# Cross-attention with an int8 layer behind it: scores of one row tile in three PSUM banks, and one accumulator for high and low context

## The edit

The work is put in order by row tiles (56 of them) in place of context tiles. The scores of one row tile against all twelve context tiles stand in three banks (`scores` has two such sets). Their first product, high times high, is made with `multiply_keys`; VectorE takes the maximum over the twelve tiles from it, TensorE turns it and spreads it, and ScalarE copies it into the 97th row of g_lo. `complete_scores` then adds the two other products to the same banks, and the exponential follows, in parts of 1,024 and 512 columns. The probabilities of a row tile go into one accumulator of 97 columns in three products: high times high context, high times low context, low times high context. GpSimd makes all low parts of the probabilities. Smaller work has one bank, one job in a slot. The host now hands in the weights and the context already turned, and the context tiles are padded to 128 columns. G's products for later batches are made in side jobs of the loop.

```diff
-        scores = psum("scores", [128, 2, 512], F32)
-        side = psum("side", [128, 2, 512], F32)
-        pc = psum("pc", [128, 4, 512], F32)
+        scores = psum("scores", [128, 2, NT * 128], F32)
+        pc = psum("pc", [128, 512], F32)
+        side = psum("side", [128, 512], F32)
...
+            def multiply_keys(n):
...
+                    if j == 0:
+                        at_least(pe, exp_done, 2 * (n - 2) + 1)
+                    if j == PART:
+                        at_least(pe, exp_done, 2 * (n - 2) + 2)
...
+                    cols = slice(j * 128, (j + 1) * 128)
+                    mm = pe.matmul(scores[:, n % 2, cols], cT_hi[0:DC, b % 2, cols], g_hi[:, rows_of(n)],
+                                   start=(j % CHUNK == 0), stop=False, skip_group_check=True)
+                mm.then_inc(keys_done, 1)
+
+            def complete_scores(n):
...
+                pe.wait_ge(row_done, n + 1)
+                for j in range(NT):
...
+                    pe.matmul(scores[:, n % 2, cols], cT_lo[:, b % 2, cols], g_hi[:, rows_of(n)], start=False,
+                              stop=False, skip_group_check=True)
+                    mm = pe.matmul(scores[:, n % 2, cols], cT_hi[:, b % 2, cols], g_lo[:, rows_of(n)], start=False,
+                                   stop=True, skip_group_check=True)
...
+            def multiply_rows(n, first, last):
...
+                    at_least(pe, u_scaled, n)
+                for j in range(first, last):
+                    if j == 0:
+                        pe.wait_ge(lo_done, 2 * n + 1)
+                    if j == PART:
+                        pe.wait_ge(lo_done, 2 * n + 2)
+                    cols = slice(j * 128, (j + 1) * 128)
+                    pe.matmul(pc[:, 0:DC + 1], prob_hi[:, n % NPB, cols], cn[0:KP, b % 2, j, 0:DC + 1],
+                              start=(j == 0), stop=False, skip_group_check=True)
+                    pe.matmul(pc[:, 0:DC], prob_hi[:, n % NPB, cols], cn[0:KP, b % 2, j, DC + 1:CN],
+                              start=False, stop=False, skip_group_check=True)
+                    mm = pe.matmul(pc[:, 0:DC + 1], prob_lo[:, n % NPB, cols], cn[0:KP, b % 2, j, 0:DC + 1],
+                                   start=False, stop=(j == NT - 1), skip_group_check=True)
...
+            def slot(n):
+                old, new = 0 <= n - 1 < NS, n + 2 < NS
+                if new:
+                    multiply_keys(n + 2)
+                if n == -2:
+                    first_g(1)
+                if n in SIDE:
+                    side_job(n)
+                if 0 <= n + 1 < NS:
+                    complete_scores(n + 1)
+                cuts = (8, 12) if n in SIDE else (4, 8)
+                if old:
+                    multiply_rows(n - 1, 0, cuts[0])
+                if new:
+                    turn_tile_max(n + 2)
+                if old and cuts[0] < cuts[1]:
+                    multiply_rows(n - 1, cuts[0], cuts[1])
+                if new:
+                    spread_max(n + 2)
+                if old and cuts[1] < NT:
+                    multiply_rows(n - 1, cuts[1], NT)
...
+            def max_of_tiles(n):
+                dve.wait_ge(keys_done, n + 1)
+                dve.tensor_reduce(tile_max[0:KP, :],
+                                  scores[0:KP, n % 2, :].rearrange("p (j c) -> p c j", j=NT), AX.X, ALU.max)\
+                    .then_inc(tile_max_done, 1)
...
+            def prob_low(n, part):
+                cols = slice(0, PART * 128) if part == 0 else slice(PART * 128, NT * 128)
+                pool.wait_ge(exp_done, 2 * n + part + 1)
+                pool.tensor_tensor(prob_lo[:, n % NPB, cols], prob[:, n % NPB, cols], prob_hi[:, n % NPB, cols],
+                                   ALU.subtract).then_inc(lo_done, 1)
```

More of the change, by code:

```diff
@@ L62 @@
 ROUND = 1.5 * 2.0 ** 23
-WARM_UP = 10
-TAIL_WARM = {("ut", 0): 10, ("ut", 1): 5, ("ft", 0): 16}
+WARM_UP = 14
 NFFN = 10
[L68 to L79, removed]
@@ L90 @@
[L90 to L108, removed]
@@ L111 @@
[L111 to L156, removed]
@@ L159 @@
[L159 to L179, removed]
+G_SETS = [(1, 2, 4), (3, 3, 3), (6, 2, 4)]
@@ new lines, in g_jobs, with side_jobs @@
+def g_jobs():
+    jobs = []
+    for first, batches, heads in G_SETS:
+        for h in range(0, H, heads):
+            jobs.append((first, batches, h, min(heads, H - h)))
+    return jobs
+G_JOBS = g_jobs()
+G_UPTO = {first: sum(1 for j in G_JOBS if j[0] <= first) for first, _, _ in G_SETS}
+G_SLOTS = [-2, -1, 0, 1, 2, 3, 10, 11, 12, 15, 19, 24, 25, 26]
+M_SLOTS = [4, 5, 7, 8]
+RHS_SLOT = 18
+M_HEADS = [slice(0, 8, 2), slice(1, 8, 2), slice(8, H, 2), slice(9, H, 2)]
+def side_jobs():
+    at = {}
+    for k, n in enumerate(G_SLOTS):
+        at[n] = ("g", k)
+    for k, n in enumerate(M_SLOTS):
+        at[n] = ("m", k)
+    at[RHS_SLOT] = ("rhs", 0)
+    for b in range(B):
+        at[NR * b + 6] = ("ut", 2 * b)
+        at[NR * b + 9] = ("ut", 2 * b + 1)
+    for p in range(NP):
+        at[2 * NR * p + 14] = ("out", 2 * p)
+        at[2 * NR * p + 17] = ("out", 2 * p + 1)
+        at[2 * NR * p + 21] = ("ft", p)
+        at[2 * NR * p + 22] = ("fm", p)
+    return at
@@ L182, in at_least, with jobs_before @@
+SIDE = side_jobs()
+LAST = NS
+assert len(SIDE) == len(G_SLOTS) + len(M_SLOTS) + 1 + 2 * B + 4 * NP
+ORDER = sorted(SIDE)
+def jobs_before(n):
+    return sum(1 for m in ORDER if m < n)
 def at_least(eng, sem, value):
-    if not isinstance(value, int) or value > 0:
+    if value > 0:
         eng.wait_ge(sem, value)
[L187 to L193, removed]
@@ L196, in use_of, with build @@
[L196 to L204, removed]
+def build(nc, x, x_turned, c_rows, c_cols, wq_t, wk_t, wv_t, w_out, b_out, rhs_t, out):
     with ExitStack() as stack:
@@ new lines, in build, with rows_of, g_target, g_source @@
+        side_full, side_hi, side_free = sem("side_full"), sem("side_hi"), sem("side_free")
+        rhs_step, ffn_step = sem("rhs_step"), sem("ffn_step")
+        rstd2_done, y_done = sem("rstd2_done"), sem("y_done")
+        def rows_of(n):
+            return slice(n * 128, (n + 1) * 128)
+        def g_target(t, k):
+            first, batches, h, heads = G_JOBS[k]
+            return t.rearrange("c (b r) -> c b r", r=ROWS)[:, first:first + batches, h * Q:(h + heads) * Q]
+        def g_source(k):
+            _, batches, _, heads = G_JOBS[k]
+            return side[0:DC, 0:batches * heads * Q].rearrange("c (b r) -> c b r", b=batches)
@@ L370, in build, with m_source, turned_u, width_u @@
+        def m_source():
+            return side[0:DC, 0:4 * D].rearrange("p (h c) -> p h c", h=4)
+        def turned_u(t, k):
+            b, m = k // 2, k % 2
+            return t[:, 0:512, b % 2] if m == 0 else t[:, 512:ROWS, b % 2]
+        def width_u(k):
+            return 512 if k % 2 == 0 else ROWS - 512
+        def g_bank(n):
+            return scores[:, 1, n * 512:(n + 1) * 512] if n < 3 else scores[:, 0, 1024:1536]
         block = stack.enter_context(nc.Block())
-        c_dram = ctx_kv.rearrange("b (p j) d -> b p j d", j=NT)
@@ L403, in _ @@
         def _(pe):
-            def side_bank(s, k):
-                at_least(pe, side_free[k % 2], s.freed(k))
-                return side[:, k % 2]
[L409 to L414, removed]
-                bank = side_bank(s, k)
-                for jj in range(TC):
-                    mm = pe.transpose(bank[0:DC, jj * KP:(jj + 1) * KP], c32[:, n2, c * TC + jj],
-                                      ident[0:KP, 0:KP])
-                mm.then_inc(ct_full, 1)
@@ L421, in make_g @@
-            def make_g(s, k, half):
-                bank = side_bank(s, k)
-                cols = slice((s.t0 + 1) * Q, (s.t0 + 2) * Q)
-                for h in range(HG):
-                    part, head = bank[0:DC, h * Q:(h + 1) * Q], half * HG + h
-                    pe.matmul(part, G_hi[:, head, :], xnT_hi[:, cols], start=True, stop=False)
-                    pe.matmul(part, G_hi[:, head, :], xnT_lo[:, cols], start=False, stop=False)
-                    mm = pe.matmul(part, G_lo[:, head, :], xnT_hi[:, cols], start=False, stop=True)
-                mm.then_inc(g_full, 1)
@@ L599, in turn_weights, with keep_clock_up @@
-            def turn_weights(w, bank, rows, block, i):
-                return pe.transpose(bank[:, i * rows:(i + 1) * rows], w[:, block * 128:(block + 1) * 128],
-                                    ident[0:rows, 0:rows])
+            def keep_clock_up(products):
+                for _ in range(products):
+                    pe.matmul(pc[0:PAIR, 0:PAIR], ones[:, :], ones[:, :], start=True, stop=True)
             def turn_x(p):
                 pe.wait_ge(xn_done, p + 1)
-                bank = scores[:, 0] if p == 0 else pc[:, 0]
+                bank = scores[:, 0, 0:512] if p == 0 else scores[:, 0, 512:1024]
@@ L617, in product_g, with three_products @@
                 if i == 3:
-                    mm.then_inc(w_full, 1)
```

(247 more changed lines are left out.)

918 lines of the change are left out of this document (296 added, 622 removed).

## The computation

```python
# x (8, 56, 128), ctx (8, 1500, 96), 16 heads of 64
def xattn(x, ctx):                       # x is layer-normed
    q, k, v = heads(x @ w_q), heads(ctx @ w_k), heads(ctx @ w_v)
    attn = softmax(einsum('bqhd,bkhd->bhqk', q, k) * 64 ** -0.5)
    return merge(einsum('bhqk,bkhd->bqhd', attn, v)) @ w_out + b_out
x = x + xattn(layernorm(x), ctx)
# rows of layernorm(x) and columns of rhs rounded to int8 by their absolute maxima
x = x + int8_product(layernorm(x), rhs) * lhs_scale * rhs_scale
```

## Where the time went without the edit

| | us |
|---|---|
| time, median of 3 runs | 331.39 (331.32 to 333.8) |
| span of the profiled execution | 329.5 |
| TensorE busy | 308.1 |
| VectorE busy | 242.5 |
| GpSimd busy | 165.0 |
| ScalarE busy | 160.2 |
| first exponential of the second pass starts | 43.9 |
| last exponential starts | 310.5 |

### One profiled run, no edit

How to read it: one execution, slowest core, us unless ns; L and a number is a source line. 1 busy time by engine, 2 the same in 40 slices (tenths; PEclk the granted TensorE clock), 3 DMA queues, 4 the chain that set the end, 5 groups by cost and what they waited for, 6 DMA issues and landing times.

```text
span 329.5 us, 8049 instructions
## 1 busy us (share of the span) xinstructions
PE 308.1 (94%) x2818; PEld 240.7 (73%) x2818; DVE 242.5 (74%) x457; ACT 160.2 (49%) x319; POOL 165.0 (50%) x172
## 2 busy tenths in 40 slices
PE   7399999699999999999899989999899989999995
PEld 6297687478767777768676877687678776778895
DVE  4456978986788676887887687868985879776464
ACT  2148976245554554346544652456345623456510
POOL 4114467565764576445844593457545745442200
PEclk9757999999999999999999999999999999999999
DMA  7510010100010001000010001000000000000000
GB/s 200 153 55 0 3 66 7 70 2 0 3 54 18 4 2 60 12 2 7 10 60 0 0 8 62 0 7 0 0 0 0 0 0 0 0 8 3 2 0 9
DMA packets 3732, 7.30 MB, mean 22 GB/s; under 512 B 232, under 2 KB 2392, under 8 KB 3712
## 3 DMA queue, kind: packets, MB, share of 16 engines
q1 hardware_dynamic: 2288, 5.53, 5.2%
q10 hardware_dynamic: 1424, 1.50, 1.9%
HBM read 6.80 MB, written 0.23 MB: 21 GB/s over the span
## 4 chain that ended last, share of the span: by engine, by line
PE 73%; DVE 14%; issue 6%; DMA 4%; ACT 1%; POOL 0%; SPq 0%; POOLq 0%; DVEq 0%
PE pc L576 14%; PE scores L551 10%; PE scores L552 9%; PE scores L553 9%; PE side L466 9%; PE pc L578 7%; DVE maxes L859 6%; DVE prob_lo L1019 4%; DMA c<-in_ctx 4%; PE side L417 4%; PE side L474 1%; ACT uT_hi L743 1%; PE side L483 1%; DVE uT_lo L893 1%; PE side L495 1%
## 5 line engine op out<-in xcount | busy, mean ns | idle before, releaser
L1128 POOL TENSOR_TENSOR prob_lo<-prob 125x448 f16<-125x448 f32 x118 | 112.8, 964 | 120.6 <-ACT prob L764 120.5
L764 ACT ACTIVATE prob<-scores 125x448 f32<-125x448 f32 x192 | 102.9, 544 | 91.5 <-PE scores L553 88.8
L859 DVE TENSOR_REDUCE maxes<-side 128x1 f32<-128x500 f32 x168 | 110.7, 673 | 12.7 <-PE side L466 8.1
L576 PE MATMUL pc<-cn,prob 125*128 125x193 f16 x672 | 95.7, 247 | 0.0
L578 PE MATMUL pc<-cn,prob_lo 125*128 125x97 f16 x672 | 91.9, 207 | 0.0
L576 PEld LDWEIGHTS pc<-cn,prob 125*128 125x128 bf16 x672 | 65.5, 98 | 8.1 <-issue 2.0
L578 PEld LDWEIGHTS pc<-cn,prob_lo 125*128 125x128 f16 x672 | 65.7, 98 | 7.4
L551 PE MATMUL scores<-g_lo,cT_hi 97*125 (+1 forms) x192 | 69.2, 361 | 0.1
L466 PE MATMUL side<-cT_hi,g_hi 96*128 96x500 f16 x168 | 63.4, 377 | 5.4 <-DVE maxes L859 5.1
L552 PE MATMUL scores<-g_hi,cT_lo 96*125 (+1 forms) x192 | 67.8, 353 | 0.0
L553 PE MATMUL scores<-g_hi,cT_hi 96*125 (+1 forms) x192 | 67.2, 350 | 0.0
(11 more groups left out here) (129 smaller groups left out, 335.5 us busy)
## 6 DMA issues: line engine op xcount, KB each, us to landing
c<-in_ctx SPq DMA_DIRECT2D x8, 562.5 KB
wq<-in_L_xattn_w_q ACTq DMA_DIRECT2D x1, 512.0 KB, 4.6
wo<-in_L_xattn_w_out ACTq DMA_DIRECT2D x1, 512.0 KB, 18.8
wk<-in_L_xattn_w_k ACTq DMA_DIRECT2D x1, 384.0 KB, 6.2
wv<-in_L_xattn_w_v SPq DMA_DIRECT2D x1, 384.0 KB, 13.0
out_y<-y SPq DMA_DIRECT2D x4, 56.0 KB, 1.6
x_in<-in_x SPq DMA_DIRECT2D x1, 168.0 KB, 6.6
rhs_in<-in_L_ffn_rhs SPq DMA_DIRECT2D x1, 64.0 KB, 17.6
```

Of the source, the lines that this page charges most:

```text
L576: pe.matmul(acc, prob_hi[:, j % NPB, rows], cn[:, b2, j, 0:CN], start=(j == 0 and r < 4), stop=False, skip_group_check=True)
L764: act.activation(prob[:, j % NPB, half * HALF:(half + 1) * HALF], scores[0:KP, half, 0:HALF], ACT.Exp).then_inc(exp_done, 1)
L859: dve.tensor_reduce(maxes[:, m // NC, m % NC:m % NC + 1], side[:, k % 2, 0:CW], AX.X, ALU.max).then_inc(side_free[k % 2], 1)
L1128: pool.tensor_tensor(prob_lo[:, j % NPB, cols], prob[:, j % NPB, cols], prob_hi[:, j % NPB, cols], ALU.subtract).then_inc(lo_pool, 1)
```

## On the chip

The kernel now needs 6.5% less time.

The changed kernel takes 308.67 us (median of 4 runs, 306.13 to 310.54); the ratio to the kernel before, measured beside it, is 0.9355, with a 95% interval of 0.921 to 0.9499. The profiled execution took 306.84 us, its span is 305.0 us. (Executions over 1.5% longer than the fastest of their kernel, which spend more time at TensorE's lower clock, are left out of every ratio here.) The prediction was 290 us, in a range of 274 to 314: the direction was right, the time lies in the range, and little more than half of the forecast gain came.

The account below looks back on a forecast made before the run. TensorE was taken to bound the kernel by its columns: 27 us of start, 246 of slots (201 row tiles, 35 side jobs, 10 waits) and a tail near 15 sum to 288, some 290 us predicted, 8 in 10 between 274 and 314.

Parts of the forecast that it names:

- Columns are what a short product costs: TensorE products: about 0.43 ns per column even when short, weight loads hidden; a row tile 3.6 us, 56 tiles 201 us.
- the sum: Whole kernel: about 27 us to the first full slot, 246 us of slots, tail near 15; 288, with the start some 290.
- VectorE follows at 3.5 to 4 us per tile: VectorE in the loop: maximum about 1.9 us, with side work and context splits 3.5 to 4 us per tile.
- Ten us of waits: Loop slots: 10 us added because VectorE is close and tiles go in lock step through one side bank.
- the side jobs: TensorE's work on g, M, turned u and output projection: an estimated 35 us.
- The start at 27 us: Prologue: without turning the weights, about 27 us to the first full slot instead of 44.
- The tail at 15 us: End of the kernel: the tail stays near 15 us.
- The feared case: Loop: chain does not fit beside the products, VectorE sets slots of 5.3 us, 339 us in all; slower had 0.10.

## Looking back

### Why the prediction was right in direction and too high in gain

**Main cause of the gain.** TensorE bounded the kernel before, and the change takes a whole pass of products away: the row maximum is now read from the product that the scores keep, where before 21 products of 500 columns per batch served only the maximum. With that first product made twice for each row tile, all else as in the changed kernel, the time went back to 330.89 us, beside 330.91 before. Of the difference of the two spans, the start gives 12.2 us (first exponential at 31.7 us, not 43.9: the weights come turned, and products for later batches and for M are no longer made there; no run separates the two) and the loop 13.3, though it took these products over; the tail is 1.0 longer.

**Columns are what a short product costs: right, and a tile is still 0.3 us dearer.** The prediction put 0.43 ns on a column even for products of 97 and 128, from rows of before. After, 128 columns cost 0.058 us and three of 97, 96 and 97 cost 0.13, so a row tile has 36 x 0.058 + 12 x 0.13 = 3.65 us, where 3.6 stood in the sum with two small products in it. With these and what lies between the groups a slot without a side job takes 3.90 us (280.47 to 284.37 us, TensorE without idle time).

**VectorE follows at 3.5 to 4 us per tile: right as a mean, and it hid the wait that took the missing gain.** From 33.0 to 293.4 us VectorE was busy 209.0 us, 3.7 per tile. (The maximum in it was priced at 1.9 us, where 673 ns per 500 columns make 2.07; it took 1.74.) But the sum had the context's splits (the subtractions that give its low part) as work of VectorE alone, lumped with side work. In the changed kernel a split of 512 columns has a median of 1.75 us and one of 576 columns 1.79, five per batch, each in front of the next tile's maximum in VectorE's queue. Most of that is waiting: a split that starts while GpSimd subtracts the low probabilities ends 0.54 or 0.62 us after that subtraction, which takes 1.89 us for 1,024 columns, and a split cut to one column still took 1.2 us in the median. With GpSimd's subtraction cut to one column whole splits took 0.68 and 0.75 us, a step of the int8 layer's rounding 0.23 us in place of 0.96, and the kernel 290.7 us. In spans: over 51 slots, by the starts of the maximum's spread on TensorE, a slot took 4.62 us in the changed kernel (48.63 to 284.37 us) and 4.33 with GpSimd cut (48.74 to 269.64); the prediction had 246 / 56 = 4.39. All slots together are 14.8 us longer than with GpSimd cut, 6.3 of it in the six around the rounding and 8.5 in the others. Cutting the splits alone to one column, from the third batch on, gave only a part, 300.13 us: though these still waited, the other slots became 6.5 us shorter in the profiled execution and TensorE was full for 50 us on end, but it still idled where VectorE does the rounding for a finished pair of batches.

That the kernel with GpSimd cut took the 290 us of the prediction is in part luck: its slots have 241.4 us of TensorE's work and 4.2 of idle time, where the sum had 236 and 10.

The trace of before held the warning. VectorE's low probabilities there, with both operands in SBUF, had a median of 0.62 us for 448 columns but a mean of 0.81 and a longest of 1.95, while its split of the context, then read from PSUM, took 0.665 to 0.676 us every time (ns min/median/max):

```profile
L1019 DVE TENSOR_TENSOR prob_lo<-prob x74: 608/624/1949, 48.2 to 313.1; 125x448 f16<-125x448 f32 x74
...
L841 DVE TENSOR_TENSOR cT_lo<-side,cT_hi x24: 665/675/676, 15.7 to 255.6; 96x500 f16<-96x500 f32 x24
```

The change hands the context in already turned, so both operands of the split now lie in SBUF. The maximum over the tiles, which reads PSUM, was not held up:

```profile
L752 DVE TENSOR_REDUCE tile_max<-scores x56: 1728/1732/1759, 24.2 to 281.9; 125x128 f16<-125x1536 f32 x56
```

The Trainium skill, "GPSIMD Engine Reference", section "Specifications", says that GpSimd shares its SBUF interfaces with VectorE and contends with VectorE's instructions that have two SBUF inputs or run in a 2-port mode; this case agrees, with 0.68 against 1.75 us.

**Ten us of waits: too few, and the work was too cheap.** Counted from the first full slot to the last context product, the slots took 33.0 to 293.4 us, 260 where the sum had 246. TensorE idled 15.1 us of them (12.7 from 60 to 270 us), where 10 stood, and with GpSimd cut 4.2. The other 245 us stand against 236 for row tiles and side jobs. At 3.90 us 56 tiles take 218 where 201 stood; an estimate of what is left for the side jobs is 27, less than their 35, with some of it due to the first slots, which still ran partly at the lower clock (0.84 and 0.86 from 30 to 50 us).

**The start at 27 us: too early by 6.** The first full slot began near 33 us (the first exponential, which gave the 44 of before, started at 31.7). The granted clock was 0.50, the lower of the two levels, from 10 to 30 us, after a first stretch in which TensorE was busy 6.31 of 10 us. The turning of the weights was gone as forecast, but the products left there ran at the lower clock as those before had. Loading the rest of x ahead of the context moved the first maximum forward by 2.2 us, and the time of the whole kernel (306.71 us) can't be told from the change's. The rest is not settled.

**The tail at 15 us: too long by 3.** 305.0 - 293.4 = 11.6 us. Start, slots and tail together, +6, +14 and -3, make the 17 us between the forecast span of 288 and 305.0.

**The feared case** was the lock step of keys, maximum, turn, spread and row copy at 5.3 us a slot. Single slots got there, the mean of 4.62 did not. Those of 5.4 to 6.15 us had the rounding in the chain; those of 5.14 us were filled by TensorE's own work, and lasted as long with GpSimd cut.

### What to carry to other kernels

Price a VectorE instruction by what runs beside it. With both operands in SBUF it waited here for the end of the GpSimd instruction that was running (1.89 us long for 1,024 columns), however narrow it was itself: one column took 1.2 us in the median, and 512 columns 1.75 where they take 0.68 alone. So a narrower split saves its own columns and not the wait; what sets the wait is the length of GpSimd's instruction and the moment at which the split starts (neither was varied by itself). The split that read PSUM waited for nothing of the kind. When an edit moves an operand from PSUM to SBUF, or gives GpSimd more work, look at the minimum and the maximum of such lines in the old trace, not at the mean. And when TensorE loses a pass, ask which engine's queue then stands in front of it: here 18 us of a possible 42 (332.6 before, 308.67 after, 290.7 with GpSimd out of VectorE's way) were left in VectorE's.

### What the runs showed of the hardware

- VectorE's subtraction with both operands in SBUF and GpSimd's took turns, each to its end: all 37 splits of the changed kernel ended 0.54 (512 columns) or 0.62 us (576) after the GpSimd subtraction in which they had started, and those cut to one column 0.02 us after. GpSimd's subtraction of 512 columns behind a whole split took 1.49 us, and 1.04 behind one of one column. A step of the rounding, with one operand in SBUF, waited likewise (0.96 us, and 0.23 with GpSimd cut).
- With GpSimd's subtraction cut to one column, VectorE's of 512 and 576 float32 columns took 678 and 752 ns. The Trainium skill, "VectorE: DVE Perf Modes", section "The TRN2 errata — SBUF-src ops pay a fixed extra latency per instruction", gives (N + 151) / 0.96 ns for a float32 addition of two tensors, by which an estimate is 691 and 757: the trace agrees within 2%.
- A wait of TensorE behind VectorE's rounding was followed in some executions by a stretch at the lower clock (0.59 and 0.56 from 262 to 270 us with the rest of x loaded first), and in the profiled execution of the changed kernel by none (1.00 from 263 to 270 us, with 1.5 us of idle time in these 7). A slot behind such a wait then took 7.93 us (260.82 to 268.75), not 5.41 (263.71 to 269.12 in the changed kernel).
